# Route logits taken ahead of the last norm, class rows centred once, norm moved into the exponential's scale, last tiles reordered

## The diff under test

The transposes for the logits read `h2`, the row ahead of its norm, and no longer `xf`. The mean is taken out by centring the 64 class rows once, on VectorE in the set-up; the transposes of the class rows wait for it. The norm's factor `rs_o` (now two buffers) goes into the scale of the exponential and, by a new VectorE instruction, into its bias. ScalarE copies the transposed rows ahead of the norm of the rows. In the drain the last tiles' choices are interleaved, the last tile's logits use a bank of their own, and the weights of the last two tiles go from VectorE to POOL.

```diff
@@ POOL
+            def weigh_rows(t):
+                ...
+                links.chain(pool.tensor_scalar(wsum[0:R, :], wreal[0:R, :], wzero[0:R, :], 1e-20, ALU.add, ALU.add))
+                links.chain(pool.tensor_tensor(winv[0:R, :], wsum[0:R, :], minus_one[0:R, :], ALU.pow))
+                links.chain(pool.tensor_scalar(wzn[0:R, :], wzero[0:R, :], winv[0:R, :], SCALE, ALU.mult, ALU.mult))
+                links.chain(pool.tensor_scalar(wfac[0:R, :], wzn[0:R, :], 1.0, winv[0:R, :], ALU.add, ALU.mult))
+                wait(pool, xf_stored[t.slot(2)], t.turn(2) * 16)
+                pool.tensor_scalar(xf[t.slot(2)][0:R, D:ROW], wsel[0:R, 0:E], wfac[0:R, :], SCALE, ALU.mult, ALU.mult).then_inc(wts_ready, 1)
             def step(s):
+                if has(s + -2):
+                    wait(pool, exp_done, (s + -2).n - 1)
-                rstd(s + -2, o_links, ..., rs_o, ...)
+                rstd(s + -2, o_links, ..., rs_o[s.slot(2)], ...)
...
+                if draining(s) and s.off > TILES:
+                    weigh_rows(s + -3)
@@ ScalarE
-                act_e.activation(ex[0:R, :], p_logits[0:R, 0:NE2], ACT.Exp, bias=nmax[0:R, :],
+                act_e.activation(ex[0:R, :], logits_of(t)[0:R, 0:NE2], ACT.Exp, bias=nmax[0:R, :], scale=rs_o[t.slot(2)][0:R, :],
...
             def drain(s):
                 if s.off == TILES:
                     square(s + -2)
+                if s.off == TILES + 1:
+                    number_tokens(s + -4)
                 norm_h(s + -1)
                 copy_T(s + -1, xn_transposed, p_xnT, xnT, attn_done, xnT_copied)
                 exp(s + -3)
                 add_hx(s + -1)
-                number_tokens(s + -4)
+                if s.off != TILES + 1:
+                    number_tokens(s + -4)
+                copy_T(s + -2, xf_transposed, p_xfT, xfT, logits_done, xfT_copied)
                 norm_o(s + -2)
                 square(s + -1)
-                copy_T(s + -2, xf_transposed, p_xfT, xfT, logits_done, xfT_copied)
...
             def step(s):
                 add_hx(s + -1)
+                copy_T(s + -2, xf_transposed, p_xfT, xfT, logits_done, xfT_copied)
                 norm_o(s + -2)
-                copy_T(s + -2, xf_transposed, p_xfT, xfT, logits_done, xfT_copied)
@@ VectorE
                     wait(dve, xf_ready, self.t.n - 1)
+                    wait(dve, xf_transposed, self.t.n - 1)
                     dve.tensor_tensor(h2[self.u][0:R, :], attn_n[0:R, :], hx[self.u][0:R, :], ALU.add).then_inc(h2_ready, 1)
...
+                def scale_maximum(self):
+                    dve.wait_ge(lmax_ready, self.t.n + 1)
+                    dve.wait_ge(rs_o_ready, self.t.n + 1)
+                    dve.tensor_scalar(nmax[0:R, :], lmax[0:R, :], rs_o[self.u][0:R, :], None, ALU.mult).then_inc(nmax_ready, 1)
...
             def drain(s, norm_o, route, slots):
                 if norm_o:
                     norm_o.scale()
                     norm_o.add()
+                if s.off <= TILES + 1:
                     route.maximum()
+                    route.scale_maximum()
                     norm_o.stats()
                     norm_o.aggregate()
+                    rank(route)
                 low_xn(s + -1)
                 if s.off == TILES:
+                    route.weights()
                     weigh_rows(route)
                     place_slots(slots)
-                elif route:
-                    place_slots(slots)
-                    weigh_rows(route)
+                if s.off == TILES + 1:
+                    route.weights()
+                    slots.read()
+                if s.off == TILES + 2:
+                    route.maximum()
+                    route.scale_maximum()
+                    place_slots(Slots(s + -4), False)
+                    rank(route)
+                    route.weights()
+                    place_slots(slots)
...
             def step(s):
                     route.maximum()
                 aggr_x(s + 2)
+                if route:
+                    route.scale_maximum()
                 if norm_o:
                     norm_o.scale()
...
             def first_step(s):
                 lower_m(0)
                 stats_x(s + 2)
                 aggr_x(s + 2)
 
+                dve.wait_ge(w_cls_loaded, 16)
+                links.chain(dve.tensor_reduce(w_cls_mean[:, :], w_cls_sb, AX.X, ALU.add))
+                links.chain(dve.tensor_scalar(w_cls_mean[:, :], w_cls_mean[:, :], 1.0 / D, None, ALU.mult))
+                dve.tensor_scalar(w_cls_sb, w_cls_sb, w_cls_mean[:, :], None, ALU.subtract).then_inc(w_cls_centred, 1)
                 dve.wait_ge(rows_loaded, 16 * 5)
                 dve.wait_ge(b1_done, 1)
@@ TensorE
             def logits(t):
                 pe.wait_ge(xfT_copied, t.n + 1)
-                wait(pe, exp_done, t.n)
+                if not final(t):
+                    wait(pe, exp_done, t.n)
...
             def step(s):
                 if draining(s):
                     mix(s + -1)
-                    positions(s + -3)
-                    table(s + -4)
-                    transpose_d(s + -2, xf_ready, xf, p_xfT, (xfT_copied,), xf_transposed)
+                    if s.off == TILES:
+                        positions(s + -3)
+                        table(s + -4)
+                    transpose_d(s + -2, h2_ready, h2, p_xfT, (xfT_copied,), xf_transposed)
+                    if s.off > TILES:
+                        if s.off == TILES + 2:
+                            positions(s + -4)
+                        table(s + -4)
+                        if s.off == TILES + 2:
+                            pe.wait_ge(pos_read, (s + -3).n)
+                            positions(s + -3)
                     return
                 positions(s + -3)
                 table(s + -4)
                 mix(s + -1)
-                transpose_d(s + -2, xf_ready, xf, p_xfT, (xfT_copied,), xf_transposed)
+                transpose_d(s + -2, h2_ready, h2, p_xfT, (xfT_copied,), xf_transposed)
...
             def set_up():
                     if m == 0:
-                        pe.wait_ge(w_cls_loaded, 16)
+                        pe.wait_ge(w_cls_centred, 1)
                         for k in range(KD):
                             last = pe.transpose(p_logits[:, k * NE2:(k + 1) * NE2], w_cls_sb[:, k * P:(k + 1) * P], ident[0:NE2, 0:NE2])
```

More of the change, by code:

```diff
@@ L149, in audio_tower @@
         rest = sb("rest", [P, KS])
-        minus_half = sb("minus_half", [P, 1])
+        minus_half, minus_one = sb("minus_half", [P, 1]), sb("minus_one", [P, 1])
         ring = sb("ring", [P, WRING, (KD + KI) * D])
@@ L176, in audio_tower @@
         rs1_h = sb("rs1_h", [P, 1])
-        st_o, mv_o, ve_o, rs_o, nm_o = sb("st_o", [P, 6]), sb("mv_o", [P, 2]), sb("ve_o", [P, 1]), sb("rs_o", [P, 1]), sb("nm_o", [P, 1])
+        st_o, mv_o, ve_o, rs_o, nm_o = sb("st_o", [P, 6]), sb("mv_o", [P, 2]), sb("ve_o", [P, 1]), [sb(f"rs_o{u}", [P, 1]) for u in range(2)], sb("nm_o", [P, 1])
         ve_a, rs_a = sb("ve_a", [P, 1]), sb("rs_a", [P, 1])
@@ L193, in audio_tower @@
         w_raw = [z[:, k, :] for z in w_pairs for k in range(2)]
+        lmax, w_cls_mean = sb("lmax", [P, 1]), sb("w_cls_mean", [NE2, 1])
         exinv, nmax, ex, exsum = sb("exinv", [P, 1]), sb("nmax", [P, 1]), sb("ex", [P, NE2]), sb("exsum", [P, 1])
@@ L282, in audio_tower @@
         rs_o_ready, rs_a_ready = sem("rs_o_ready"), sem("rs_a_ready")
-        logits_done, nmax_ready, exp_done, route_links = sem("logits_done"), sem("nmax_ready"), sem("exp_done"), sem("route_links")
+        w_cls_centred, weight_links, logits_done, lmax_ready, nmax_ready, exp_done, route_links = sem("w_cls_centred"), sem("weight_links"), sem("logits_done"), sem("lmax_ready"), sem("nmax_ready"), sem("exp_done"), sem("route_links")
         mask_ready, wts_ready, pos_done, pos_read = sem("mask_ready"), sem("wts_ready"), sem("pos_done"), sem("pos_read")
@@ L318, in audio_tower, with final, logits_of @@
         PEELED = 6
+        def final(t):
+            return isinstance(t.i, int) and t.off == TILES - 1
+        def logits_of(t):
+            return bank[0] if final(t) else p_logits
         def draining(s):
@@ L513, in _ @@
             pool.iota(over_list[:, 0:1], pattern=[[0, 1]], base=E - 1, channel_multiplier=0)
+            pool.memset(minus_one[:, :], -1.0)
             pool.memset(zero_row, 0.0).then_inc(zeros_made, 1)
@@ L543, in rstd @@
                         links(pool.tensor_scalar(one_more[0:R, :], rs[0:R, :], 1.0, None, ALU.add))
+            def weigh_rows(t):
+                if not has(t):
+                    return
+                links = Links(pool, weight_links, (t.n - (TILES - 2)) * 4)
+                pool.wait_ge(route_links, t.n * 11 + 7 - (4 if final(t) else 0))
+                stand(pool)
+                links.chain(pool.tensor_scalar(wsum[0:R, :], wreal[0:R, :], wzero[0:R, :], 1e-20, ALU.add, ALU.add))
```

(45 more changed lines are left out.)

## The computation

```python
h = h + rmsnorm_attention(layernorm(h))         # called h2 in the kernel
xf = layernorm(h)                               # over 512 columns, no gain, eps 1e-5
logits = xf @ w_cls.T                           # 64 classes, 32 of them experts
scores = softmax(logits)
_, idx = top_k(scores + bias, 8)
w = take(scores, idx); w = w / (w.sum() + 1e-20) * 1.5
routed = idx < 32                               # the others are "zero experts"
pos = place of the row among all rows of its expert (dropped from 256 on)
out = sum over chosen experts of w * expert(xf), times (1 + sum of w of the zero experts)
h = h + out
```

## Where the time went without the edit

| what | value |
|---|---|
| median of 3 runs | 482.51 us (480.82 to 483.45) |
| the profiled execution: time / span | 481.23 us / 479.4 us |
| set-up, up to the first matmul of step 1 | 0 to about 68.5 us |
| tiles, steps 1 to 11 | 68.5 to about 206 us |
| drain, steps 12 to 15, and table of slots, to `slot_row` | 206 to 235.73 us |
| experts and final sum | 237 to 479.4 us |
| 100 to 150 us: PE, DVE, ACT, POOL busy | 47.62, 45.97, 28.93, 23.13 us |
| granted clock, 100 to 180, 206 to 215, 215 to 225, 225 to 237 us | 1.00, 0.62, 0.83, 0.50 |
| one DVE tensor_scalar, 128x512 (L1192), alone | 0.48 us |
| one DVE tensor_reduce, 128x512 (L1303), alone | 0.69 us |
| one DVE tensor_tensor, 128x512 (L1207) | 0.69 us |

### Profiler output for the unedited kernel

One profiled execution on the slowest core, in us unless ns is written; L12 is line 12 of the kernel. 1 busy time (PEld: TensorE's weight loads), 2 busy tenths in 40 slices (PEclk: granted clock), 3 DMA queues, 4 the chain that ended last, 5 costly groups with the idle time before them and its releaser, 6 DMA issues.

```text
span 479.4 us, 7801 instructions
## 1 busy us (share of the span) xinstructions
PE 385.3 (80%) x1820; PEld 288.4 (60%) x1820; DVE 363.7 (76%) x784; ACT 278.3 (58%) x443; POOL 174.4 (36%) x284
## 2 busy tenths in 40 slices
PE   0789959999999999974279999999999999999100
PEld 0554428777777778753157777767677777776000
DVE  1772686799999998867678888888888888888022
ACT  2552013655655564343368888888888888886100
POOL 5100012534444443331264445454554455422200
PEclk9999979999999999977579999999999999999755
DMA  7996104637622111111059999999999999984499
GB/s 233 357 301 250 31 17 160 197 101 204 200 84 81 44 45 46 46 46 55 21 174 290 330 333 340 328 331 345 333 338 371 332 314 348 360 295 50 64 398 356
DMA packets 49528, 102.47 MB, mean 214 GB/s; under 512 B 6635, under 2 KB 7275, under 8 KB 49360
## 3 DMA queue, kind: packets, MB, share of 16 engines
q1 hardware_dynamic: 42604, 90.61, 54.4%
q0 software_dynamic: 6752, 11.15, 11.5%
q10 hardware_dynamic: 132, 0.27, 0.2%
HBM read 88.40 MB, written 19.32 MB: 225 GB/s over the span
## 4 chain that ended last, share of the span: by engine, by line
PE 19%; DVE 15%; issue 6%; DMA 5%; ACT 5%; SPq 1%; ACTq 1%; POOLq 0%; DVEq 0%
PE bank L1591 11%; DVE m_lo L1324 7%; PE bank L1615 6%; ACT w_hi L801 3%; DMA ring<-odd_sums 3%; DVE w_lo L1329 2%; DVE xT_lo L1334 2%; PE bank L1575 2%; DVE xn L1318 1%; ACT xnT L813 1%; DMA sums<-xt,row_idx 1%; DMA small<-token_rows,slot_row 1%; DVE xnT_lo L1339 1%; SPq L478 1%; DVE ring L1388 0%
## 5 line engine op out<-in xcount | busy, mean ns | idle before, releaser
L1324 DVE TENSOR_TENSOR w_lo<-ring,w_hi 128x1024 fp32r<-128x1024 f32 x38 | 46.3, 1219 | 3.3 <-DMA small<-token_rows,slot_row 3.3
L1329 DVE TENSOR_TENSOR w_lo<-ring,w_hi 128x1024 fp32r<-128x1024 f32 x37 | 45.0, 1216 | 0.0
L1324 DVE TENSOR_TENSOR m_lo<-ring,m_hi 128x1024 fp32r<-128x1024 f32 x36 | 43.9, 1218 | 0.0
L801 ACT CAST w_hi<-ring 128x1024 fp32r<-128x1024 f32 x37 | 38.4, 1039 | 0.0
L795 ACT CAST w_hi<-ring 128x1024 fp32r<-128x1024 f32 x38 | 38.1, 1057 | 0.0
L795 ACT CAST m_hi<-ring 128x1024 fp32r<-128x1024 f32 x36 | 36.1, 1056 | 0.2 <-issue 0.2
L1339 DVE TENSOR_TENSOR xnT_lo<-bank,xnT 128x256 fp32r<-128x256 f32 x37 | 15.7, 424 | 26.2 <-ACT xnT L813 25.4
L568 POOL DMA_INDIRECT small<-token_rows,slot_row x24 | 29.6, 1232 | 12.5 <-issue 12.5
L687 ACT ACTIVATE x<-xt,nm_x,rs_x 128x1024 f32<-128x1024 f32 x12 | 14.9, 1241 | 30.4 <-POOL nm_x L541 30.4
L1428 PE MATMUL bank<-w_hi,xT 128*128 128x512 f32 x96 | 28.3, 441 | 1.2 <-ACT xT L655 1.2
L1529 PE MATMUL bank<-ring 128*128 128x512 f32 x64 | 28.2, 594 | 0.0
(11 more groups left out here) (249 smaller groups left out, 1046.6 us busy)
## 6 DMA issues: line engine op xcount, KB each, us to landing
ring<-in_L_ffn_w_gate_up_dram SPq DMA_DIRECT2D x37, 1024.0 KB, 7.8
ring<-in_L_ffn_w_down_dram SPq DMA_DIRECT2D x37, 512.0 KB, 9.2
xt<-in_x_dram SPq DMA_DIRECT2D x51, 64.0 KB
sums<-h SPq DMA_DIRECT2D x12, 256.0 KB, 2.0
odd_sums<-h SPq DMA_DIRECT2D x12, 256.0 KB, 5.9
token_rows<-xf SPq DMA_DIRECT2D x11, 272.0 KB, 2.2
ring<-sums SPq DMA_DIRECT2D x4, 736.0 KB, 8.0
ring<-odd_sums SPq DMA_DIRECT2D x4, 736.0 KB, 9.3
```

Source lines behind the costliest of these rows:

```text
L801: act_e.copy(wdn_hi[u], wdn[w]).then_inc(wdn_hi_ready, 1)
L1324: dve.tensor_tensor(wgu_lo[u][:, half, :], wgu[w][:, half, :], wgu_hi[u][:, half, :], ALU.subtract).then_inc(wgu_lo_ready, 1)
L1329: dve.tensor_tensor(wdn_lo[u], wdn[w], wdn_hi[u], ALU.subtract).then_inc(wdn_lo_ready, 1)
```

## Forecast, written ahead of the run

The prediction took TensorE to set the pace in the set-up and VectorE to bound the tile loop. From 482.5 us it counted +4.6 set-up, 0 loop, -0.5 drain and +0.4 clock: 487.0 us, between 483.3 and 489.5 us.

## On the chip

Run time went up by 0.8%.

The kernel became slower: 485.50 us (median of 6, 484.35 to 486.71) against 481.41 us for the kernel before, timed beside it (6 runs, 480.72 to 483.45). The ratio is 1.008, 95% interval 1.0052 to 1.0108.

The account below looks back on a forecast made before the run.

Parts of the forecast that it names:

- The stall: Set-up: TensorE's remaining matrix groups start 4.6 us later, behind VectorE's centring, and no slack takes the delay up.
- The clock after the stall: Whole kernel: 0.4 us added for a lower granted clock after the new stall in the set-up.
- The loop: Tile loop: VectorE, with its wait for POOL's rs_a, is the bound; TensorE's freed wait moves elsewhere; counted 0.
- The new scaling of the maximum: Tile loop: about 0.25 us a tile on VectorE, falling into its wait for POOL's rs_a.
- One reason given: Tile loop: POOL's rs_a follows VectorE's statistics in a chain that TensorE doesn't touch; no separate size.
- The drain: After the loop: gains and costs on the last tiles, written as a sum of about minus 0.5 us.
- The last logits no longer wait for their norm: Drain: the last tile's logits need not wait for its norm's factor, worth about 3 us.
- ScalarE's square of the last tile: Drain: ScalarE copies and normalises tile 10 before squaring tile 11, so the square starts about 2.1 us later.
- Tile 10's slots: Drain: VectorE places the previous tile's slots between the last logits and the last choice, costing 1.7 us.
- The weights leave VectorE: Drain: the weights no longer run on VectorE, a gain of 1.6 us.
- The strongest way to the other side: TensorE bounds the loop: 5.1 us return, drain gives 2 us, near 480 us; faster by over 0.5%: chance 0.10.

## Review

### Why the prediction was right, and which of its terms were mis-sized

**The main cause.** The changed kernel is slower because TensorE waits in the set-up for the class rows, which VectorE centres at the end of a piece of its queue. With only the centring and its wait put into the kernel before, the time rose from 481.96 to 487.93 us. With the whole change but the class rows transposed one group of matmuls later, so that nothing waits, it fell to 479.34 us, under the kernel before. The wait costs about 6 us, and the rest of the change gains about 2.5 us.

**The stall: right.** The forecast was that TensorE starts 4.6 us later in the set-up and that no slack takes this up. TensorE's transposes of the class rows began 4.4 us later, and its later wait for VectorE's state row was as long as before (5.36 and 5.35 us). In the set-up TensorE and VectorE wait for each other in turn, and this chain passed the delay on whole.

**The clock after the stall: the term that was too small.** The forecast allowed 0.4 us, with no row behind the figure. The granted clock was 1.00 before the 4.26 us of idle time and 0.50 in the 6 us behind it, and the next group of matmuls took 9.77 us for 7.13 us: 2.6 us. With unused matmuls in the place of the idle time it took 7.13 us again, at clock 1.00. The Trainium skill, "TensorE: Matmul & The Clock Gate", Part 1, says that the default state is throttled and that sustained activity releases it; this trace agrees, as the clock was back at 0.99 in the 5 us behind those six, in which TensorE was busy throughout. The set-up lost 7.3 us in all, not 5.0 us.

**The loop: near 0 forecast, 1.0 us gained.** The step said that VectorE with its wait for POOL bounds the loop, so that TensorE's freed wait moves elsewhere. TensorE's 5.3 us of waiting for the normalised row went, and 4.0 us of other waits came (for ScalarE's copy of `xn` and for VectorE's mask); its whole idle time went from 7.9 to 7.6 us. With VectorE's statistics read over 64 and not 512 columns, and nothing taken from TensorE, the kernel became 3.4 us faster, 3.1 us of it in the loop. So VectorE, or a chain through its statistics, does bound most of it; no run took work from TensorE. What was missed is that VectorE had waited 3.6 us for logits, of which 2.7 us went. The new scaling of the maximum (0.21 us a tile) was forecast to fall into waits; VectorE's busy time in the loop rose by 1.2 us (114.8 to 116.0) while the loop became shorter, which fits, but no run takes the scaling away alone. One reason given was too strong: that POOL's factor `rs_a` stands in a chain that TensorE doesn't touch. It is computed from ScalarE's square of TensorE's mix. In the loop that square is ready in time and POOL comes to it late, behind a chain that follows VectorE's statistics (at 130 us of the kernel before the square ended at 130.6 us, and POOL began on it at 132.7 us, behind `rs_h`). In the drain the square itself is what POOL waits for.

**The drain: 0.5 us forecast, 1.2 us gained.** The forecast had four terms, which add up to minus 0.8 us and not to the minus 0.5 us that was written. The last logits no longer wait for their norm: 3 us forecast; from the start of the addition that forms `h2` of the last tile to the logits it was 6.2 us and became 2.5 us, 3.7 us. ScalarE's square of the last tile stands behind a copy and a norm of tile 10: 2.1 us forecast; the square came 1.4 us later and `h2` 1.3 us later. Tile 10's slots stand between the last logits and the last choice: 1.7 us forecast; from the last logits to the last mask it was 4.0 us and became 5.6 us, 1.6 us. The weights leave VectorE: 1.6 us forecast, 0.4 us measured from the last mask to the table of slots, where VectorE now waits 0.87 us for TensorE. Together, with the 1.3 us of `h2`, that is minus 1.2 us. The logits' gain was forecast 0.7 us too small, the cost of the square 0.8 us too large and the gain of the weights 1.2 us too large, so the errors offset each other in part. With the square put back in front, in the kernel whose class rows are transposed later, the slots were ready 1.9 us earlier (25.5 to 23.6 us) and the ratio fell from 0.9950 to 0.9905. The Trainium skill, "PSUM — Partial Sum Buffer", section "Engine vs sequencer instructions", says that the queues of ScalarE, VectorE and GpSimd are strict FIFO; the trace agrees: TensorE's mix of the last tile ended at 222.4 us, and the square of it began at 224.4 us, behind the copy and the norm.

**Between slots and gathered rows** another 0.5 us went. Every kernel with the whole change shows 4.9 to 5.0 us there, for 5.4 us before and with the centring alone; no run shows why.

**The sum.** 482.5 + 4.6 + 0.4 - 0.5 was to give 487.0 us; 485.50 us was measured, inside the range. 1.1 us of the difference is the starting point: the 482.5 us were the median of three executions, six gave 481.41 us. Against that the change cost 4.1 us, and 4.5 us were forecast. That the total came so near is in part luck. In the traces the set-up lost 2.3 us more than forecast and the drain, the loop and what follows gained 2.3 us more. The first tile took 0.9 us more, but that is not the stall's: in other kernels it took 9.3 us with no stall in the set-up and 8.2 us with one, for 8.7 us before. The difference of the medians is 1.4 us below that of the traces, which no run here assigns to a stage.

**The strongest way to the other side** was that TensorE bounds the loop and the time ends near 480 us. It did not happen: the loop gave 1.0 us, not 5.1 us.

### What to carry to other kernels

Preparing an operand once instead of per tile isn't free of the critical path: look in the consumer's queue for the place where its wait stands, and in the producer's queue for what comes ahead of it. Here one group of matmuls further down in TensorE's queue was worth 6 us. Price a new stall on TensorE with the slow matmuls behind it, not by its length alone: here 4.3 us of waiting cost another 2.6 us. When a wait is removed from an engine that isn't the bound of a loop, expect it back under another name, and when a copy is moved forward in a queue, ask which instruction it now stands in front of. When work is moved off a queue, ask what it had covered: here 1.6 us of weights left VectorE, and a wait of 0.87 us for TensorE came out from behind them.

### What the runs showed of the hardware

- TensorE at granted clock 1.00 up to 40 us, idle for 4.26 us, then ran at 0.50 for 6 us: sixteen records of a 128x512 matmul took 9.77 us, 10.08 us in another kernel with the same wait, and 7.13 us where it had not stood idle. Five unused matmuls (4.46 us) in the idle time kept the clock at 1.00.
- VectorE's statistics instruction took 0.676 us over 512 fp32 columns and 0.206 us over 64: about 1.05 ns a column and 0.14 us beside it, worked out from the two.
- On one column POOL's power took 0.57 us, where VectorE's reciprocal took 0.16 us. With the last tiles' row weights moved to POOL the stretch from the last mask to the table of slots became 0.4 us shorter (4.0 to 3.6 us); no run has this move alone.
